# Second attention of an audio tower on one core: mixing by key tile between the steps, norm and gate in parts, keys copied by two engines

**Profile.** How to read it: one execution, slowest core, us unless ns; L and a number is a source line. 1 busy time by engine, 2 the same in 40 slices (tenths; PEclk the granted TensorE clock), 3 DMA queues, 4 the chain that set the end, 5 groups by cost and what they waited for, 6 DMA issues and landing times.

```text
span 2368.0 us, 40001 instructions
## 1 busy us (share of the span) xinstructions
PE 2123.7 (90%) x13433; PEld 1717.0 (73%) x13433; DVE 1493.7 (63%) x3600; ACT 1163.2 (49%) x1644; POOL 338.6 (14%) x495
## 2 busy tenths in 40 slices
PE   8689999999999999999999977888888888885797
PEld 3368988898889888988898864555555555553697
DVE  1566766676667667766777655666666666663243
ACT  2454544454445444545455425556555555552353
POOL 0000000000000000000000010122122122222354
PEclk9679999999999999999999989999999999996899
DMA  4000000000000000000000000000000000001784
GB/s 124 0 1 1 1 0 0 0 0 0 0 0 0 0 0 0 0 0 0 0 0 0 0 0 0 3 16 9 9 18 9 9 16 10 9 12 44 234 268 148
DMA packets 25717, 55.71 MB, mean 24 GB/s; under 512 B 10198, under 2 KB 10204, under 8 KB 25552
## 3 DMA queue, kind: packets, MB, share of 16 engines
q1 hardware_dynamic: 13392, 41.82, 5.7%
q0 software_dynamic: 11712, 12.37, 2.0%
q10 hardware_dynamic: 576, 1.06, 0.1%
HBM read 40.49 MB, written 15.68 MB: 24 GB/s over the span
## 4 chain that ended last, share of the span: by engine, by line
PE 80%; DVE 7%; issue 5%; ACT 5%; POOL 1%; DMA 1%; DVEq 0%; POOLq 0%; SPq 0%; ACTq 0%
PE ps L543 22%; PE ps L516 5%; PE ps L554 5%; PE ps L695 5%; PE ps L530 4%; PE ps L531 4%; PE ps L652 4%; PE ps L489 3%; PE ps L672 3%; PE ps L451 3%; PE ps L841 3%; PE ps L850 3%; PE ps L491 3%; PE ps L490 3%; PE ps L640 2%
## 5 line engine op out<-in xcount | busy, mean ns | idle before, releaser
L543 PE MATMUL ps<-val,prob 124*128 124x129 f32 x4864 | 606.0, 275 | 0.2 <-ACT prob L924 0.2
L543 PEld LDWEIGHTS ps<-val,prob 124*128 124x128 f32 x4864 | 591.9, 192 | 18.3 <-ACT prob L924 0.4
L1267 DVE TENSOR_REDUCE mx<-ps 124x2 f32<-124x992 f32 x256 | 301.3, 1190 | 170.2 <-PE ps L652 165.5
L981 ACT ACTIVATE prob<-ps 124x992 f32<-124x992 f32 x256 | 255.7, 1000 | 274.5 <-PE ps L672 274.0
L924 ACT ACTIVATE prob<-ps 124x992 f32<-124x992 f32 x256 | 243.5, 998 | 250.3 <-PE ps L531 250.3
L1213 DVE TENSOR_REDUCE mx<-ps 124x2 f32<-124x992 f32 x256 | 292.9, 1186 | 99.5 <-PE ps L516 99.4
L1472 POOL MEMSET prob<- 124x64 f32 (+6 forms) x224 | 70.1, 313 | 1307.4 <-PE ps L523 1292.5
L1188 DVE TENSOR_SCALAR mixed<-ps,rden 128x16 f32<-128x16 f32 (+7 forms) x944 | 209.5, 332 | 6.6
L530 PE MATMUL ps<-xb,yb 68*124 68x496 f32 x512 | 210.6, 411 | 0.8 <-DVE xb L1194 0.8
L531 PE MATMUL ps<-xa,ya 128*124 128x496 f32 x512 | 198.4, 387 | 0.0
L672 PE MATMUL ps<-q2f,k 128*124 128x496 f32 x512 | 164.5, 403 | 33.7 <-DVE mx L1267 32.2
(11 more groups left out here) (177 smaller groups left out, 3248.5 us busy)
## 6 DMA issues: line engine op xcount, KB each, us to landing
we<-in_moe_w SPq DMA_DIRECT2D x39, 578.0 KB, 4.8
xr<-routed SPq DMA_DIRECT2D x39, 258.0 KB, 3.4
toks<-in_xt SPq DMA_DIRECT2D x4, 750.0 KB, 9.6
routed<-pad SPq DMA_DIRECT2D x5, 258.0 KB, 4.3
out<-y,xr POOLq DMA_INDIRECT x78, 4.0
routed<-pad ACTq DMA_DIRECT2D x4, 258.0 KB, 4.5
mixed<-in_att_w SPq DMA_DIRECT2D x1, 1024.0 KB, 19.0
routed<-pay,place_i POOLq DMA_INDIRECT x64, 4.2
```

Of the source, the lines that this page charges most:

```text
L543: mm = pe.matmul(bank[:, at:at + D + 1], prob[h % 2][:, t, col:col + 128], val[:, t, h, :], start=opens and t == 0, stop=closes and t == N ...
L981: act.activation(prob2[:, 2 * n:2 * n + 2, t, :], bank2(g, "score", i)[0:R, :, 0:S], ACT.Exp, scale=float(E2) ** -0.5).then_inc(exp2_done, 1)
L1267: dve.tensor_reduce(mx2[1 - g][:, t, n, 32 + t:32 + t + 65:64], bank2(g, "max", i)[0:R, :, 0:S], AX.X, ALU.max).then_inc(max2_done, 1)
```

**Old kernel.**

- time, median of three runs: 2371.04 us (2370.49 to 2376.27)
- profiled execution, its own time: 2370.31 us
- its span in the profile: 2368.0 us
- TensorE busy over the span: 2123.7 us (90%)
- VectorE busy over the span: 1493.7 us (63%)
- ScalarE busy over the span: 1163.2 us (49%)
- GpSimd busy over the span: 338.6 us (14%)
- 1590 to 1660 us (second attention): TensorE, VectorE, ScalarE, GpSimd busy: 58.02, 46.93, 40.08, 17.05 us of 70

**Computes.**

```python
# h: (16, 496, 128); q, k, v: heads of 16
q = (x @ Wq + bq).reshape(b, s, 8, 16)
k = (x @ Wk + bk).reshape(b, s, 8, 16)
v = (x @ Wv + bv).reshape(b, s, 8, 16)
scores = einsum('bqhd,bkhd->bhqk', q, k) / sqrt(16)
attn = softmax(scores)
o = einsum('bhqk,bkhd->bqhd', attn, v).reshape(b, s, 128) @ Wo + bo
h = layernorm(x + o)
probs = softmax(h @ gate_W + gate_b)
idx, gw = argmax(probs), max(probs)
...
# one expert for each token: gelu(t @ W1[idx] + b1[idx]) @ W2[idx] + b2[idx], times gw
```

**Patch.** The mixing of a half row is made in four parts, one for each key tile: parts 0 to 2 go between the steps 4 to 7 of the half row, part 3 behind the first step of the next. The turning of the mixed values (`turn_o4`) comes two steps later than before. In the first four steps the scores come ahead of the scores for the maxima. The projection of the next row's queries and keys starts at step 0 in place of 2, and the keys are spread at step 6 in place of after step 7. The keys' copy out of PSUM is one half on ScalarE and one on VectorE. Layer norm (`norm_u`, `norm_u_roots`, `norm_u_end`) and gate (`gate_start`, `gate_pick`, `gate_end`) are taken apart and put between the maxima, the gate's end one row later. On GpSimd the split for the row comes one row earlier.

```diff
--- before.py
+++ after.py
@@ -279,11 +279,11 @@
 
 
         def loop_units(values):
-            units = [(kind, i) for i in range(8) for kind in ("max", "score")]
-            units.insert(12, ("q", 0))
-            if values:
-                units.insert(6, ("v", 0))
-            return units + [("k", 0), ("turn", 0)]
+            units = []
+            for i in range(8):
+                units += [("score", i), ("max", i)] if i < 4 else [("max", i), ("score", i)]
+                units += [("v", 0)] * (values and i == 2) + [("q", 0)] * (i == 4) + [("k", 0)] * (i == 6)
+            return units + [("turn", 0)]
 
         UNITS = [(g, *u) for g in range(G2) for u in loop_units(g == 0)]
         assert len(UNITS) % 3 == 0
@@ -314,7 +314,7 @@
                 return v2_kept, b + 1
             if kind == "turn":
                 return qf_done, m + 2
-            return (q2_done if kind == "q" else k2_done), m + 3
+            return (q2_done, m + 3) if kind == "q" else (k2_done, 2 * (m + 3))
 
         def pair_free(pe, b, g, kind, i=0):
 
@@ -646,7 +646,7 @@
                 m, (t, n) = b * G2 + g + 1, unit(i)
                 if i == 0:
                     pe.wait_ge(q2_done, m + 1)
-                    pe.wait_ge(k2_done, m + 1)
+                    pe.wait_ge(k2_done, 2 * (m + 1))
                 pair_free(pe, b, g, "max", i)
                 for a in range(2):
                     mm = pe.matmul(bank2(g, "max", i)[0:R, a, 0:S], q2[1 - g][:, n, t * R:(t + 1) * R], k2[1 - g][a][:, n, :],
@@ -681,20 +681,21 @@
                                    start=True, stop=True)
                 mm.then_inc(v2_made, 1)
 
-            def mix2(b, g, post):
+            def mix2(b, g, t, post):
 
                 m = b * G2 + g
-                pe.wait_ge(exp2_done, 8 * m + 8)
-                pe.wait_ge(v2_kept, b + 1)
-                if post:
-                    pe.wait_ge(t_kept if g else of_kept, b)
-                elif g:
-                    pe.wait_ge(o_tok_done, m)
-                for t in range(NT):
-                    for j in range(4):
-                        mm = pe.matmul(pv[32 * j:32 * j + 32, 0:S], val2[:, t, 4 * g + j, :], prob2[:, j, t, :],
-                                       start=t == 0, stop=t == NT - 1, tile_position=(0, 32 * j))
-                mm.then_inc(o4_made, 1)
+                if t == 0:
+                    pe.wait_ge(v2_kept, b + 1)
+                    if g:
+                        pe.wait_ge(o_tok_done, m)
+                    elif post:
+                        pe.wait_ge(of_kept, b)
+                pe.wait_ge(exp2_done, 8 * m + 2 * t + 2)
+                for j in range(4):
+                    mm = pe.matmul(pv[32 * j:32 * j + 32, 0:S], val2[:, t, 4 * g + j, :], prob2[:, j, t, :],
+                                   start=t == 0, stop=t == NT - 1, tile_position=(0, 32 * j))
+                if t == NT - 1:
+                    mm.then_inc(o4_made, 1)
 
             def turn_o4(m):
                 pe.wait_ge(o4_kept, m + 1)
@@ -712,10 +713,10 @@
             def out_product(b):
                 pe.wait_ge(of_kept, b + 1)
                 pe.wait_ge(zres_ready, b + 1)
-                if not isinstance(b, int) or b < B - 2:
-                    pe.wait_ge(xl_done, 2 * b + 5)
+                if not isinstance(b, int) or b:
+                    pe.wait_ge(rank_kept, b)
                 else:
-                    pe.wait_ge(rank_kept, b)
+                    pe.wait_ge(xl_done, 5)
                 for t in range(NT):
                     tok = slice(t * R, (t + 1) * R)
                     pe.matmul(tiles(pm)[:, t, :], zres[:, tok], ident, start=True, stop=False)
@@ -724,19 +725,17 @@
 
             def turn_t(b):
                 pe.wait_ge(t_ready, b + 1)
-                if not isinstance(b, int) or b < B - 1:
-                    pe.wait_ge(o_tok_done, 2 * b + 3)
-                for t in range(NT):
-                    mm = pe.transpose(pv[:, t * R:(t + 1) * R], pay[:, t, 0:D], ident[0:R, 0:R])
-                mm.then_inc(t_turned, 1)
-
-            def logits(b):
-                pe.wait_ge(t_kept, b + 1)
                 if not isinstance(b, int) or b < B - 2:
                     pe.wait_ge(xl_done, 2 * b + 6)
                 else:
                     pe.wait_ge(u_done, b + 1)
                 for t in range(NT):
+                    mm = pe.transpose(pm[:, t * R:(t + 1) * R], pay[:, t, 0:D], ident[0:R, 0:R])
+                mm.then_inc(t_turned, 1)
+
+            def logits(b):
+                pe.wait_ge(t_kept, b + 1)
+                for t in range(NT):
                     mm = pe.matmul(tiles(pm, NE)[:, t, :], tc[:, t * R:(t + 1) * R], w2a[:, P_GW:P_GW + NE],
                                    start=True, stop=True)
                 mm.then_inc(lg_made, 1)
@@ -744,6 +743,8 @@
             def rank(b):
 
                 pe.wait_ge(pick_made, b + 1)
+                if not isinstance(b, int) or b < B - 3:
+                    pe.wait_ge(xl_done, 2 * b + 7)
                 above, ones = cst[0:R, C_UP:C_UP + R], cst[0:R, C_ONES:C_ONES + R]
 
                 pe.matmul(ranks[:, :, :], above, picks[:, :, :], start=True, stop=False)
@@ -759,13 +760,14 @@
             spread(-1, 0, "q", 0, 0, xq_made)
             spread(-1, 0, "k", 0, 4, xk_made)
             project2(1, 1, 0)
-            for i in range(6):
+            for i in range(5):
                 max_unit(-1, 1, i)
             take_high(1)
             spread(-1, 1, "q", 1, 0, xq_made)
-            for i in range(6, 8):
+            for i in range(5, 7):
                 max_unit(-1, 1, i)
             spread(-1, 1, "k", 1, 4, xk_made)
+            max_unit(-1, 1, 7)
             turn_max2(-1, 1)
 
             def row2(b, post, routes, last=False):
@@ -773,42 +775,52 @@
                     m = b * G2 + g
                     more = not (last and g)
                     for i in range(8):
+                        if i < 4:
+                            score_unit(b, g, i)
                         if more:
                             max_unit(b, g, i)
-                        score_unit(b, g, i)
+                        if i >= 4:
+                            score_unit(b, g, i)
                         if i == 0 and (g or post):
-                            turn_o4(m - 1)
-                        if g == 0:
-                            if i == 1 and routes:
+                            mix2(b if g else b - 1, 1 - g, 3, post)
+                        if i == 0 and not last:
+                            if g == 0 and routes:
+                                pe.wait_ge(lg_done, b - 1)
+                            if g and post:
+                                pe.wait_ge(u_done, b)
+                            project2(m + 2, g, b + 1)
+                        if i == 2:
+                            if not last:
+                                take_high(m + 2)
+                            if g or post:
+                                turn_o4(m - 1)
+                            if g == 0:
+                                values2(b)
+                        if i == 3 and g == 0:
+                            if post:
+                                turn_o(b - 1)
+                            if routes:
                                 rank(b - 2)
-                            if i == 2:
-                                values2(b)
-                            if i == 3 and post:
-                                turn_o(b - 1)
-                            if i == 7 and post:
-                                out_product(b - 1)
-                        elif post:
-                            if i == 4:
+                        if i == 4:
+                            if not last:
+                                spread(b, g, "q", m + 2, 0, xq_made)
+                            if g and post:
                                 turn_t(b - 1)
-                            if i == 6:
+                        if i == 4 + (g == 0):
+                            mix2(b, g, 0, post)
+                        if i == 5 and g == 0 and post:
+                            out_product(b - 1)
+                        if i == 5 + (g == 0):
+                            mix2(b, g, 1, post)
+                        if i == 6:
+                            if g and post:
                                 logits(b - 1)
-                        if not last:
-                            if i == 2:
-                                if g:
-                                    if post:
-                                        pe.wait_ge(u_done, b)
-                                elif routes:
-                                    pe.wait_ge(rank_kept, b - 1)
-                                project2(m + 2, g, b + 1)
-                            if i == 4:
-                                take_high(m + 2)
-                            if i == 5:
-                                spread(b, g, "q", m + 2, 0, xq_made)
-                    if not last:
```

(120 more changed lines are left out.)

**Estimate beforehand.** No engine is full; the order of the work bounds the stage. Gain 4.5 us less stall about 3 is 1.5 us over some 27 half rows: 40 us, less 1 to 2 us of tail, giving 2332 us, range 2304 to 2360.

**Effect.** The kernel now needs 3.5% more time.

The kernel after takes 2454.97 us (median of four runs, 2451.54 to 2457.85) against 2371.41 us: the ratio is 1.0347, with a 95% interval of 1.0326 to 1.0369. It is 84 us slower; the forecast was 2332 us.

A forecast was written before the change was run, and what follows sets the result against it.

The forecast's parts named there:

- A new stall of about 3 us at the end of the half row: End of each half row, second attention: TensorE, with only the turning to do, waits about 3 us for VectorE.
- the norm at 1.1 us: Within VectorE's work at the half row's end: norm statistics, 4 x 279 ns, every second half row.
- A gain of 4.5 us between the steps: Second attention, between the steps: fewer TensorE waits and refills, 4.5 us gained for each half row.
- 1.6 us for the mixed values: Turning the mixed values two steps later removes all waits on their copy, 1.6 us for each half row.
- another 2 us of waits on maxima and small copies: Mixing in quarters between steps removes most waits on maxima and small copies, another 2 us for each half row.
- 1 us for filling the array again after each wait: TensorE between the steps: cost of refilling the array after waits saved, about 1 us for each half row, an estimate.
- -1.5 forecast: Net of gain and new stall in the second attention: each half row 1.5 us shorter.
- some 27 half rows: Number of half rows over which the net 1.5 us was counted, giving 40 us.
- VectorE's load as the danger on the other side: Half row's end: VectorE late from keys and norm, stall 5 us, 0.5 us lost each, 2384 us; slower given 0.11.

**Why the prediction was wrong.**

The main cause of the 84 us: the change took TensorE's work away from the end of the half row, where the next scores hang on a chain over VectorE. The mixing, 3.5 us of products that had stood between the turning of the maxima and the next scores, went between the steps; the keys' spreading went ahead of the last step, into the bank that the turning needs next. With the mixing alone put back behind the turning the kernel took 2414 us, with the keys' spreading alone put back 2453 us, with both put back 2363 us, against 2455 us for the change and 2371 us before. Neither undone alone gives the time back (41 us, and 2 us that are not clear of noise), both together give 92: with the block alone the turning still waits 2.1 us in each half row for the keys' copy, with the keys alone the first scores wait 3.4 us for the sum. About half of the loss, 40 us, comes by way of TensorE's clock, which falls behind the gaps: with products that nobody reads put into them, and nothing else changed, the kernel took 2415 us.

Point by point, for one half row (the loop's were 22.8 us before and 25.6 us after):

- **A new stall of about 3 us at the end of the half row: right in size, half right in its make-up.** After the change TensorE waits 20.9 us in 18 half rows for the keys' copy ahead of the turning and 36.5 us in 18 for the sum ahead of the first scores, 3.2 us together. The prediction had the turning run at once and the whole stall behind it, and it put the norm at 1.1 us, the statistics alone, where VectorE's first part of the norm held the sum up for 2.5 us (1612.51 to 1615.04). In fact the turning takes the pair of banks that held the spread keys; it must wait until both engines have copied them, and they can copy only after the last scores have read the old keys. That the total came out is partly luck.
- **A gain of 4.5 us between the steps: the step that failed.** It was put together from 1.6 us for the mixed values, another 2 us of waits on maxima and small copies, and 1 us for filling the array again after each wait. TensorE's waits before, all of them, are 75.5 us in 20.2 half rows, 3.7 us each, and the prediction took nearly all of that as gain. What stayed between the steps after is 22.8 us in 18, 1.3 us each: 2.4 us were gained, the 1.6 of the mixed values in full and 0.8 of the others, in place of 2. The third term was an estimate that no row carried, and nothing of it came: TensorE waited 4.5 times in a half row before (91 waits in 20.2) and 5 times after (90 in 18), and behind a wait the second pair of scores starts 0.55 us after the first (1599.90 to 1600.45), against 0.44 to 0.46 where no wait stands ahead, so filling again cost about 0.1 us a wait. What the quarters did to the work itself has the other sign. A quarter of the mixing holds TensorE for 0.97 us (1607.38 to 1608.35 us in the trace after) where a quarter of the block took 0.87 (3.46 us for four): 0.4 us lost in a half row.
- **The clock: left out.** The granted clock was 1.00 from 1500 to 1960 us before and 0.93 after. It fell to 1.2 GHz behind the gaps at the end of the half rows, and two products of the first scores took 1.19 us instead of 0.72. With products that nobody reads in the gaps it was 1.00 again, the first scores started as late as without them, and a row took 48.2 us instead of 51.1: 1.5 us for each half row. In the Trainium skill, "TensorE: Matmul & The Clock Gate", section "HAM oscillation — how this bites in real kernels" tells of the same pattern, a loop whose waits let the gate throttle again so that each next piece starts cold. The trace agrees with the pattern, for the 1.19 us stand right behind the gap, but not with its size: the waits of that page's example last about 3 to 5 us, and here two gaps of 1.15 and 1.40 us with the turning between them were enough.
- **The sum.** Stall +3.2, clock +1.5, quarters +0.4, waits between the steps -2.4: +2.7 us for each half row, against 2.8 measured (51.1 less 45.6 us, halved) and -1.5 forecast. Of the difference 2.5 us are the gain that was put too high and 1.5 us the clock. The prediction counted some 27 half rows; the loss runs over 31.
- **VectorE's load as the danger on the other side: not the cause by itself.** The prediction had the slow case as a VectorE that is late because of keys and norm, at 2384 us. With the keys' copy all on ScalarE and the norm's first part behind the sum, the kernel took 2453.7 us, as slow as the change. With the mixing and the keys' spreading put back and all of that work left on VectorE, it took 2362.7 us, faster than before by 0.4% (0.25% to 0.53%). With the mixing beside it, that load did not make the kernel slower than before.

Where the extra 0.1 us of each quarter comes from was not tried by itself. In the Trainium skill, "TensorEngine Tiling (Array Packing)", section "Key Properties", says that changing the tiling mode drains TensorE; the mixing is in tiles of 32 columns and the steps are not, and quarters change the mode four times as often. The 0.97 against 0.87 us agree with that rule and do not prove it.

**What to carry to other kernels.**

Before a block of work is broken up to fill small waits, ask what it covers where it stands: the 3.5 us of mixing were the only thing between a turning and the products that hang on it over another engine. A gain from waits is at most the sum of the waits in the list: here 3.7 us for each half row, of which 2.4 were gained, while 3.2 us of new waits came up elsewhere. Add it up first, and do not count on all of it. When two moves open the same gap, undo both at once as well as each alone: here one move undone gave 41 us, the other nothing clear of noise, and the pair 92.

**What the runs showed of the hardware that was not expected.**

- 19 additional products of 496 columns in each row, read by nobody, made the kernel 40 us faster (2455 to 2415 us), by keeping the granted clock at 1.00.
- Gaps of 1.15 and 2.68 us with 1 us of work between them, or of 1.15 and 1.40 us in the other half row, were each followed by about 3.4 us at a granted clock near 0.5 (0.55 and 0.52). Before, with gaps of up to 1.6 us that stood apart, it was 1.00 from 1500 to 1960 us. With the mixing alone put back, a single gap of 2.12 us (up to 1605.55) was followed by a granted clock of 1.00 up to 1612 us. So the length of one gap does not tell by itself whether the clock falls.
- VectorE took 1256 ns for its half of the keys' copy (64x992), where ScalarE takes 1082 ns for the same.
